# Who normalizes the steps of the second dispatch: ScalarE takes VectorE's half

## What was changed

In the second dispatch (`add_attention` is true, `first` false) ScalarE normalizes every step but step 0. VectorE computes the shifts of both steps of a pair (one small operation of 128 x 4 more per pair) and normalizes none but step 0. The counts that the waits look for follow. The first dispatch is as before.

```diff
@@ def route @@
-        KR = KN + 1
+        KR, KR2 = KN + 1, KN + 2
+        def normed(s):
+            if first:
+                return (s_C, s_Ca)[s % 2], KC * (s // 2 + 1)
+            return (s_Ca, KC * s) if s else (s_C, KC)
@@ VectorE: refine, shifts @@
-                ch = Chain(dve, s_rs, KR * p + i)
+                ch = Chain(dve, s_rs, (KR * p if first or p == 0 else KR2 * p - 1) + i)
-                wait(dve, (s_rs, KR * (s // 2) + KN))
+                wait(dve, (s_rs, (KR * (s // 2) if first or s < 2 else KR2 * (s // 2) - 1) + KN))
@@ VectorE, first pair @@
+            if add_attention:
+                shifts(2)
             shifts(3)
-            normalize(2)
+            if first:
+                normalize(2)
             hidden(1)
             shared(0)
@@ VectorE, pairs 1 to 6 @@
                 if more:
+                    if add_attention:
+                        shifts(a + 2)
                     shifts(b + 2)
-                    normalize(a + 2)
+                    if first:
+                        normalize(a + 2)
                     hidden(b)
                     rows(p)
                     shared(a)
@@ ScalarE: normalize, copy_rows @@
-                wait(act, (s_rs, KR * (s // 2 + 1)), (s_sc[s % 4], SC * ((s - NR) // 4 + 1)))
+                wait(act, (s_rs, KR * (s // 2) + KN + 1 if first or s < 2 else KR2 * (s // 2) + KN + s % 2), (s_sc[s % 4], SC * ((s - NR) // 4 + 1)))
-                act.wait_ge((s_C, s_Ca)[s % 2], KC * (s // 2 + 1))
+                wait(act, normed(s))
@@ TensorE: transposes @@
-                wait(pe, ((s_C, s_Ca)[s % 2], KC * (s // 2 + 1)), (s_nT, s - 1))
+                wait(pe, normed(s), (s_nT, s - 1))
```

## The computation

```python
x = x + 0.5 * ffn(layernorm(x))
x = x + attention(layernorm(x))
x = x + 0.5 * ffn(layernorm(x))

def ffn(x):                                    # x: [8192, 128]
    normed = (x - mean) * rsqrt(var + 1e-5) * gamma + beta
    probs = softmax(normed @ router_w.T)       # 8 experts
    top_v, top_i = top_k(probs, 2)
    gates = softmax(top_v)
    out = sum over e of comb[:, e] * swiglu(normed, gate_up_w[e], down_w[e])
    return out + swiglu(normed, shared_gate_up_w, shared_down_w)
```

## The kernel as it stood

| what | value |
|---|---|
| time, median of 3 runs | 2146.44 us |
| the profiled execution's own time | 2143.49 us |
| its span in the trace | 2141.7 us |
| second dispatch, about | 1698 to 1822 us of the span |
| expert tiles of the second layer, about | 1823 to 2089 us |
| combine | 2097 us to the end |
| 1780 to 1800 us: PE, DVE, ACT, POOL busy | 17.64, 16.69, 11.76, 15.12 of 20 us; granted clock 0.91 |
| 1880 to 1920 us: PE, DVE, ACT, POOL busy | 40.00, 28.23, 22.57, 30.81 of 40 us; granted clock 1.00 |
| VectorE's normalizing, one block of 128 x 128 | 342 ns (median of 32) |
| ScalarE's normalizing, one block of 128 x 128 | 480 ns (median of 32) |

### Its profile

The page is one execution under the profiler, slowest core; times in us unless marked ns, Lnnn a source line. Parts: engine busy times, 40 slices in busy tenths (PEclk is TensorE's granted clock), DMA queues, the critical chain, the costliest instruction groups (busy, mean ns, idle before and its releaser), DMA issues. The chain is left out here.

```text
span 2141.7 us, 64005 instructions
## 1 busy us (share of the span) xinstructions
PE 2003.2 (94%) x22860; PEld 1217.0 (57%) x22861; DVE 1887.1 (88%) x4073; ACT 1309.2 (61%) x3174; POOL 1254.0 (59%) x1841
## 2 busy tenths in 40 slices
PE   8899999778999999999999999999999888999990
PEld 4589999533444444444444444444444465999990
DVE  7887776677999999999999999999999888867667
ACT  5665555476666666666666666666666455555550
POOL 4777775334555555555555555655555467777550
PEclk8999999999999999999999999999999998999995
DMA  5354422484011012201201120121000243322218
GB/s 174 91 137 145 147 84 62 140 262 112 2 41 41 18 26 41 41 2 41 41 25 19 41 41 2 41 61 28 16 7 7 94 150 111 107 87 86 73 51 240
DMA packets 168318, 157.30 MB, mean 73 GB/s; under 512 B 52370, under 2 KB 140562, under 8 KB 167506
## 3 DMA queue, kind: packets, MB, share of 16 engines
q1 hardware_dynamic: 148896, 117.75, 21.1%
q0 software_dynamic: 17280, 35.56, 4.9%
q10 hardware_dynamic: 1874, 0.51, 0.1%
HBM read 90.96 MB, written 66.75 MB: 74 GB/s over the span
## 5 line engine op out<-in xcount | busy, mean ns | idle before, releaser
L1487 ACT ACTIVATE probs<-ps_scores,neg_max 128x512 f32<-128x512 f32 x1024 | 694.8, 683 | 397.0 <-DVE neg_max L1461 395.8
L1379 PE MATMUL ps_scores<-c_relw,stat_rel 64*64 64x512 f32 x4096 | 937.4, 596 | 0.0
L1461 DVE TENSOR_REDUCE neg_max<-ps_scores 128x1 f32<-128x512 f32 x1024 | 646.4, 665 | 8.5 <-PE ps_scores L1379 7.5
L1454 DVE STREAM_TRANSPOSE probs_T<-probs 128x1024 f32<-128x1024 f32 x512 | 628.0, 1227 | 0.1
L1367 PE MATMUL ps_scores<-keys,stat_keys 64*64 64x512 f32 x2560 | 588.2, 595 | 0.5 <-ACT probs L1487 0.5
L1379 PEld LDWEIGHTS ps_scores<-c_relw,stat_rel 64*64 64x64 f32 x4096 | 278.5, 132 | 277.9 <-issue 208.9
L1367 PE MATMUL ps_scores<-c_batch,stat_keys 64*64 64x512 f32 x1536 | 352.6, 595 | 4.6 <-POOL stat_rel L1314 2.6
L1312 POOL TENSOR_TENSOR stat_keys<-queries_by_head,c_mask 128x128 f32<-128x128 f32 x320 | 151.9, 475 | 312.9 <-PE ps_scores L1379 312.9
L1339 PEld LDWEIGHTS ps_values<-probs_T,values_diag 128*32 128x32 f32 x8192 | 208.2, 109 | 204.9 <-issue 203.7
L1339 PE MATMUL ps_values<-probs_T,values_diag 128*32 128x128 f32 x8192 | 276.1, 276 | 0.8 <-DVE probs_T L1454 0.8
L1367 PEld LDWEIGHTS ps_scores<-keys,stat_keys 64*64 64x64 f32 x2560 | 171.6, 132 | 122.7 <-issue 112.4
(11 more groups left out here) (305 smaller groups left out, 3693.1 us busy)
## 6 DMA issues: line engine op xcount, KB each, us to landing
c_batch<-dispatched SPq DMA_DIRECT2D x142, 129.0 KB, 2.2
qkv_record<-f1c_rec SPq DMA_DIRECT2D x16, 768.0 KB, 3.9
c_Os<-expert_out SPq DMA_DIRECT2D x32, 256.0 KB, 4.2
c_batch<-qkv_record SPq DMA_DIRECT2D x24, 256.0 KB
keys<-qkv_record SPq DMA_DIRECT2D x20, 256.0 KB
f1c_Y<-expert_out SPq DMA_DIRECT2D x16, 256.0 KB, 4.3
attn_out_T<-attn_out SPq DMA_DIRECT2D x16, 256.0 KB, 2.0
c_Os<-attn_out_T SPq DMA_DIRECT2D x16, 256.0 KB, 3.2
```

What stands on the lines that cost most here:

```text
L1379: m = nc.tensor.matmul(out, SR[n // 2 % NS][p, h, :, :].rearrange("p h a -> p (h a)"), R[p, w0:w0 + L], start=False, stop=True)
L1454: nc.vector.transpose(PT[G % 2][:, :, 2 * pair:2 * pair + 2, :, :].rearrange("p r i h a -> p r (i h a)"), Pr[U % NPAIR][:].rearrange("p i ...
L1461: nc.vector.reduce_max(nmx[U % NPAIR][:, n % 2:n % 2 + 1], psS[U % NPAIR][:, n % 2, :], AX, negate=True).then_inc(s_mx, 1)
L1487: nc.scalar.activation(Pr[s][:, n % 2, :], psS[s][:, n % 2, :], ACT.Exp, bias=nmx[s][:, n % 2:n % 2 + 1], accum_out=rs[:, G % 2, tt:tt + 1 ...
```

## On the chip

The edit hardly moved the run time (+0.47%).

The changed kernel takes 2158.32 us (median of 10 runs, 2153.59 to 2163.74), the kernel before 2148.35 us (median of 11, 2144.09 to 2151.35). The ratio is 1.0047, with a 95% interval from 1.0035 to 1.0059: 10 us slower. So the two traces lie 18 us apart and show more than the change costs: 5.2 of the 18 lie ahead of the second dispatch, in code that is the same in both.

The account below looks back on a forecast made before the run. It took a chain through VectorE and ScalarE, TensorE beside it, to bound the second dispatch's loop over pairs. First pair 1.4 us, five pairs 5.4, last hand-over 0.6: about 7.5 us more, so 2154 us, range 2149 to 2159.

Parts of the forecast that it names:

- VectorE's relief buys nothing: End of a pair, second dispatch: the 1.11 us VectorE is spared lie before a wait that ScalarE ends, and gain nothing.
- The late Silu: End of six pairs, second dispatch: four more ScalarE activations make Silu, product, ranks and next residual about 1.57 us later.
- Part of it is taken up by VectorE's waits for TensorE: Later pairs: TensorE slips only about 0.6 us, VectorE's waits shrink by 0.4 us usually, 1.1 in one; 2.3 subtracted.
- The first pair: First pair, second dispatch: VectorE already waits 0.46 us for logits, so about 1.4 of ScalarE's extra 1.57 us comes through.
- GpSimd and the expert tiles only move: Behind the loop: GpSimd's scatters can catch up; expert tiles keep TensorE busy, starting and ending later by the same amount.

## Looking back

### Why the prediction was right in direction and low in size

The forecast was 2154 us, 7.5 us more than the 2146.4 us known then, in a range of 2149 to 2159. The kernel took 2158.3 us, 10 us more than the kernel before (7.5 to 12.7). The time fell in the range, near its upper end, partly because the 2146.4 us known then were a median of three and 1.9 us low. The direction was right, and the sum was a quarter too small, a difference at the edge of the noise.

The main cause is ScalarE's own work. Four more activations per pair stand ahead of its Silu and of its evacuation of the transposes, and both are waited for. Giving ScalarE this load alone, with VectorE still normalizing its half, made the kernel slower by the same ratio as the whole change: 1.0047 (1.0033 to 1.0062) against 1.0047 (1.0035 to 1.0059).

- **VectorE's relief buys nothing: right.** The forecast put the 1.11 us per pair in front of a wait that ScalarE ends. With the load alone VectorE waits 2.71 us for the Silu, with the relief too 3.66 us, and the time is the same within the noise of 3 to 4 us. Only ahead of the second pair did the relief show, as 0.95 us.
- **The late Silu, about 1.55 us in each later pair: right as a duration.** ScalarE normalizes for 3.19 us instead of 1.65. Moving the Silu between the two normalizings, with the evacuation of the transposes left late, took 1.54 us off the wait and 4 us off the time, where six times 1.54 would be 9.2.
- **Part of it is taken up by VectorE's waits for TensorE, 0.4 us in a usual pair: right where the clock is full.** In two kernels that were given more matmuls on zeros in TensorE's waits, one pair took 15.36 us with the change and 14.33 without, both at a granted clock of 1.00: 1.03 us, so 0.5 is taken up. The forecast's own working of this term does not come out: 0.4 us in four usual pairs and 1.1 in one make 2.7 us, and 2.3 were subtracted; with 2.7 the whole sum would be 7.1 us. In the trace of the changed kernel as a whole the waits for the output projection and the shared expert did not shrink by the 2.3 us that were subtracted, but grew from 5.3 to 8.2 us. TensorE ran at a granted clock of 0.83 there and 0.89 before.
- **The first pair, 1.4 us, nearly all of ScalarE's extra time: too small as far as the runs go.** With the change in the first pair alone the kernel was 5.6 us slower (3.6 to 8.2). The chain is the one that the forecast had: TensorE first waits 0.97 and 0.88 us for the normalized rows, and VectorE waits 3.06 us for the logits instead of 0.46. But the 0.46 was read from one trace, in which TensorE had its full clock at this place. In another kernel the same instructions with the old first pair had a wait of 1.96 us there and took 12.79 us instead of 9.54, at a granted clock of 0.73 instead of 1.00. So how much of the 5.6 us is the wait and how much the clock stays open.
- **GpSimd and the expert tiles only move: right.** The expert tiles started 18.1 us later in the trace and their last matmuls 18.2 us later, and GpSimd's last scatter only 9.0 us later.
- **The clock, which the forecast left out: a likely part of the missing 2.5 us, not shown.** More matmuls on zeros in TensorE's waits gave 4 us to the changed kernel and 5.5 us to the kernel before, so the clock costs several us in both. They did not bring the two to one clock: over all runs the changed kernel had 0.969 and the kernel before 0.971 without them, 0.971 and 0.975 with them, and the distance went from 10.0 to 11.6 us. The runs of one kernel differ by 1.0 to 1.6 us for each thousandth of the mean clock; by that, an estimate, about 8 of the 10 us are left at a like clock, close to the 7.5 of the forecast. Whether the change lowers the clock, or chance did, stays open. By its section on the clock gate, the Trainium skill's page "TensorE: Matmul & The Clock Gate" has the reduced clock as the default state, which activity lifts. The traces of the two kernels with more matmuls agree: the granted clock over the dispatch rose from 0.89 to 0.93 and from 0.83 to 0.88.

What stays open is how the 10 us divide between the first pair, the later pairs and the clock. The first pair was worth 5.6 us alone (uncertain by 2.2) and 2.1 us on top of the later pairs with the Silu between (uncertain by 3.4). The traces don't decide it: up to the second odd step's product the dispatch took 37.38 us with the first pair changed alone, 37.59 and 37.64 us in two kernels with the old first pair and a low clock, and 34.38 us in the kernel before.

### What to carry to other kernels

Before work is moved from one engine to another, look at what ends the wait just behind it on each of the two. Work taken from an engine in front of a wait comes back as waiting, and work given to an engine in front of something that others wait for is paid, except for what another wait takes up: here 1.11 us off VectorE was worth nothing that could be measured, and 1.54 us onto ScalarE cost 1.03 us in the one pair seen at the full clock. A kernel that has the load alone, without the relief, tells this. Where a stretch's length hangs on TensorE's clock, as 9.54 against 12.79 us for the same instructions here, one profile of it is no basis for a term of a sum; and two kernels that are compared to find what the clock does have to be seen at the same clock first.

### What the runs showed of the hardware

- More matmuls on zeros, put where TensorE waits, made the kernel before faster by 5.5 us (ratio 0.9974, 0.9965 to 0.9984), though TensorE got 42 more matmul records in the dispatch (648 against 606). Four of its stretches (2, 3, 5 and 6) took 14.33 to 14.39 us in the trace, where they had taken 14.41 to 15.34; stretch 1 took 17.46 us instead of 14.24, so that the traces' dispatches are equally long (125.09 and 124.96 us) and the gain stands on the medians.
- The kernel before, unchanged, took 2151.7 us in the median of seven runs with a mean granted clock of 0.969, and 2145.4 us in that of four runs with 0.973.
- The same instructions on all engines took 9.54 us at a granted clock of 1.00 and 12.79 us at 0.73; the down projection's eight matmuls 1.14 us at 1.00 and 2.05 us at 0.50.
- The normalizing of 128 x 128 blocks from SBUF on ScalarE took 1.65 us for four and 3.19 us for eight, so 0.39 us for each further one, though one is recorded at 480 ns (median of 32): neighbours overlap in the records. The same four took VectorE 1.11 us.
